# Ternary feed-forward weights made on ScalarE inside a convolution stage, and their turning joined to the turning back of x

### What does this kernel compute?

```python
def _act_quant(a):
    scale = QB / jnp.clip(jnp.max(jnp.abs(a), axis=-1, keepdims=True), 1e-05)
    q = jnp.clip(jnp.round(a * scale), -QB, QB) / scale
    return _ste(a, q)

def _weight_quant(w):
    s = jnp.clip(jnp.mean(jnp.abs(w)), 1e-05)
    q = jnp.clip(jnp.round(w / s), -1.0, 1.0) * s
    return _ste(w, q)

def _bitlinear(x, w):
    return jnp.einsum('bsd,od->bso', _act_quant(x), _weight_quant(w))
...
x = x + _L0_xattn_ref(ctx_2048, ctx_2048, _layernorm(x, axis=-1), L0_xattn_ssm_kernel, L0_xattn_D, 8)
x = x + _L0_ffn_ref(_layernorm(x, axis=-1), L0_ffn_norm_w, L0_ffn_w_gv, L0_ffn_w_out)
```

### Which lines change?

`ssm_attention` now also prepares both weights. During heads 0 to 11 ScalarE takes the sum of magnitudes of one 1 MB chunk per head; the sums pass through DRAM to all partitions, VectorE makes both scales after head 13, and during heads 14 to 25 ScalarE makes one chunk per head ternary, which is stored to DRAM as bf16. `transpose_out` loads these chunks again, turns them between the batches of x, ScalarE evicts them, TensorE reads the convolution's result in place of a copy, and VectorE takes the statistics batch by batch. Both `ternary_weight` stages are gone. Some buffers share one arena. In the diff `...` stands for what is left out, mostly removed lines that the listing above has.

```diff
@@ -117,14 +120,30 @@
 ROWS = HD0 + WRAPPED
+    def __init__(self, buf):
+        self.buf, self.at = buf, 0
+    def __call__(self, *shape):
+        n = math.prod(shape)
+        v, self.at = self.buf[:, self.at:self.at + n], self.at + n
+        names = "abcd"[:len(shape)]
+        return v.rearrange(f"p ({' '.join(names)}) -> p {' '.join(names)}", **dict(zip(names, shape)))
...
-def ssm_attention(nc, kpad, qT, cT):
...
+W1C, W2C = F1 // P // 4, F2 // L
+WC = W1C + W2C
+def ssm_attention(nc, kpad, qT, cT, arena, gv, wo, tern, sums_out, scales):
     NB4 = LT * B
+    TOTAL_H, TERN_H = 14, 16
     with Stage(nc, "ssm") as st:
...
+        cut = Cut(arena)
+        strip, kw, qw = cut(2, L), cut(2, NB4, WRAP), cut(2, NB4, WRAP)
+        kv, terms = cut(2, LT, B * ND * HD0), cut(2, B, ROWS * HD0)
...
+        wf, wqf = st.sb("wf", [P, 2, 4, L]), st.sb("wqf", [P, 4 * L])
+        wq, wide = wqf[:, :].bitcast(BF16).rearrange("p (s i d) -> p s i d", s=2, i=4), wqf[:, 0:WC * P]
+        sums, tot, rs = st.sb("sums", [P, WC]), st.sb("tot", [P, 2]), st.sb("rs", [P, 2])
...
@@ -272,23 +302,75 @@
         @block.sync
         def _(sp):
...
+            def strip_in(h):
+                sp.wait_ge(strip_free, h + 1)
+                src = kpad[h:h + 1, 1:1 + L]
+                src = bass.AP(tensor=src.tensor, offset=src.offset, ap=[[1, P], [1, L]])
+                sp.dma_start(strip[:, h % 2, :], src).then_inc(sl[h % 2], 16)
+            def weight_in(c, used, value):
+                if value > 0:
+                    sp.wait_ge(used, value)
+                if c < W1C:
+                    src = gv[4 * c * P:4 * (c + 1) * P, :].rearrange("(i p) d -> p i d", p=P)
+                else:
+                    src = wo[(c - W1C) * P:(c - W1C + 1) * P, :].rearrange("p (i d) -> p i d", d=L)
+                sp.dma_start(wf[:, c % 2, :, :], src).then_inc(w_loaded[c % 2], 16)
+            for h in range(H0):
+                strip_in(h)
+                if h < WC:
+                    weight_in(h, sum_done, h - 1)
+                if h == WC:
+                    sp.wait_ge(sum_done, WC)
+                    for lo, hi in ((0, W1C), (W1C, WC)):
+                        dst = sums_out[0:1, lo * P:hi * P].rearrange("a (p c) -> (a p) c", p=P)
+                        sp.dma_start(dst, sums[:, lo:hi]).then_inc(sum_out, 16)
+                if h == WC + 1:
+                    sp.wait_ge(sum_out, 32)
+                    src = sums_out[0:1, :]
+                    sp.dma_start(wide, bass.AP(tensor=src.tensor, offset=src.offset, ap=[[0, P], [1, WC * P]])).then_inc(wide_in, 16)
+                if TERN_H - 2 <= h < TERN_H - 2 + WC:
+                    c = h - TERN_H + 2
+                    weight_in(c, tern_done, c - 1)
+                if TERN_H < h <= TERN_H + WC:
+                    c = h - TERN_H - 1
+                    sp.wait_ge(tern_done, c + 1)
+                    sp.dma_start(tern[c], wq[:, c % 2, :, :].rearrange("p i d -> p (i d)")).then_inc(tern_out[c % 2], 16)
+            for slot in range(2):
+                sp.wait_ge(tern_out[slot], 16 * WC // 2)
         @block.scalar
         def _(act):
...
+            def windows(h):
+                for src, dst, free, done in ((cT, kw, kw_free, kw_done), (qT, qw, qw_free, qw_done)):
+                    act.wait_ge(free, h + 1)
+                    nc.scalar.copy(dst[:, h % 2, :, 0:HD0], head(src, h)).then_inc(done, 1)
+                    nc.scalar.copy(dst[:, h % 2, :, HD0:WRAP], head(src, h)[:, :, 0:WRAP - HD0]).then_inc(done, 1)
+            def magnitudes(c):
+                act.wait_ge(w_loaded[c % 2], 16 * (c // 2 + 1))
+                nc.scalar.activation(wq[:, c % 2, :, :], wf[:, c % 2, :, :], ACT.Abs, accum_out=sums[:, c:c + 1]).then_inc(sum_done, 1)
+            def ternary(c):
+                act.wait_ge(w_loaded[c % 2], 16 * (WC // 2 + c // 2 + 1))
+                if c == 0:
+                    act.wait_ge(rs_done, 1)
+                    act.wait_ge(biased, 2)
+                if c >= 2:
+                    act.wait_ge(tern_out[c % 2], 16 * (c // 2))
+                w = wf[:, c % 2, :, :]
+                k = int(c >= W1C)
+                nc.scalar.activation(w, w, ACT.Identity, scale=rs[:, k:k + 1], bias=up[:, 0:1]).then_inc(rounded, 1)
+                act.wait_ge(rounded, c + 1)
+                nc.scalar.activation(wq[:, c % 2, :, :], w, ACT.Sign, bias=down[:, 0:1]).then_inc(tern_done, 1)
+            for h in range(H0):
+                windows(h)
+                if h < WC:
+                    magnitudes(h)
+                if TERN_H <= h < TERN_H + WC:
+                    ternary(h - TERN_H)
...
+            nc.vector.memset(up[:, :], ROUND).then_inc(biased, 1)
+            nc.vector.memset(down[:, :], -ROUND).then_inc(biased, 1)
             nc.vector.memset(terms[:, :, :, :], 0.0).then_inc(cleared, 1)
             dve.wait_ge(cleared, 1)
+            def scale():
+                dve.wait_ge(wide_in, 16)
+                ch = Chain(dve, total)
+                nc.vector.tensor_reduce(tot[:, 0:1], wide[:, 0:W1C * P], AX.X, ALU.add)
+                ch.step(nc.vector.tensor_reduce(tot[:, 1:2], wide[:, W1C * P:WC * P], AX.X, ALU.add))
+                for k, n in enumerate((W1C, W2C)):
+                    ins = nc.vector.tensor_scalar(scales[k][:, :], tot[:, k:k + 1], 1.0 / (n * P * 4 * L), 1e-5, ALU.mult, ALU.max)
+                ch.step(ins)
+                for k in range(2):
+                    ins = nc.vector.reciprocal(rs[:, k:k + 1], scales[k][:, :])
+                ins.then_inc(rs_done, 1)
             body(0, 0, first=True)
             body(1, 1)
...
+            with dve.Fori(1, TOTAL_H // 2) as g:
+                body(2 * g, 0)
+                body(2 * g + 1, 1)
+            scale()
+            with dve.Fori(TOTAL_H // 2, H0 // 2) as g:
                 body(2 * g, 0)
                 body(2 * g + 1, 1)
             add(H0 - 1, LT - 1)
-def transpose_out(nc, x, qT, X, ident):
...
+def transpose_out(nc, x, qT, X, ident, identb, tern, w1T, w2T, norm):
+    XS = 4
+    FIRST = 2
     with Stage(nc, "tout") as st:
...
+        norm = norm(st)
...
         @block.sync
         def _(sp):
...
+            def x_in(n):
+                if n >= XS:
+                    sp.wait_ge(x_done, CT * (n - XS + 1))
+                sp.dma_start(xin[:, n % XS, :, :], x[n].rearrange("(t p) l -> p t l", p=P)).then_inc(xl[n % XS], 16)
+            def w_in(c):
+                if c >= 2:
+                    sp.wait_ge(w_done, 2 * (c - 1))
+                sp.dma_start(wq[:, c % 2, :, :], tern[c].rearrange("p (i d) -> p i d", d=L)).then_inc(wl[c % 2], 16)
+            for n in range(B):
+                x_in(n)
+                if n < 2:
+                    w_in(n)
+                if 0 <= n - FIRST - 1 and n - FIRST + 1 < WC:
+                    w_in(n - FIRST + 1)
+        @block.tensor
+        def _(pe):
+            def batch(n):
+                for t in range(CT):
+                    if n >= 2:
+                        pe.wait_ge(x_done, CT * (n - 2) + t + 1)
+                    for lt in range(LT):
+                        i = nc.tensor.transpose(pt[CT * (n % 2) + t][:, lt * P:(lt + 1) * P], qT[:, lt, n, t * P:(t + 1) * P], ident[:, :])
+                    i.then_inc(t_done, 1)
+            def weight(c):
+                pe.wait_ge(wl[c % 2], 16 * (c // 2 + 1))
+                for half in range(2):
+                    if c >= 2:
+                        pe.wait_ge(w_out, 2 * (c - 2) + half + 1)
+                    for j in range(2):
+                        for k in range(4):
+                            i = nc.tensor.transpose(pw[2 * (c % 2) + half][:, j, k, :], wq[:, c % 2, 2 * half + j, k * P:(k + 1) * P], identb[:, :])
+                    i.then_inc(w_done, 1)
+            for n in range(B):
+                batch(n)
+                if 0 <= n - FIRST < WC:
+                    weight(n - FIRST)
         @block.scalar
         def _(act):
...
         @block.vector
         def _(dve):
...
+            for n in range(B + 1):
+                if n < B:
+                    dve.wait_ge(xl[n % XS], 16 * (n // XS + 1))
                     for t in range(CT):
                         dve.wait_ge(t_done, CT * n + t + 1)
...
+                        nc.vector.tensor_tensor(at(X, CT * n + t), pt[CT * (n % 2) + t][:, :], xin[:, n % XS, t, :], ALU.add).then_inc(x_done, 1)
+                if n > 0:
+                    dve.wait_ge(x_done, CT * n)
+                    norm.tile_stats(dve, CT * (n - 1), n - 1, group=CT)
+            norm.finish_vector(dve)
...
         constants(nc, ident, identb)
         X = sb("X", [P, NT, L])
...
+        with (nc.sbuf_tensor("arena", [P, ARENA], F32) as arena, nc.sbuf_tensor("res0", [P, NT], F32) as res0,
+              nc.sbuf_tensor("res1", [P, NT], F32) as res1, nc.sbuf_tensor("s1", [P, 1], F32) as s1,
+              nc.sbuf_tensor("s2", [P, 1], F32) as s2):
```

(121 more changed lines are left out.)

### What did one profiled run look like?

The page is one execution under the profiler, slowest core; times in us unless marked ns, Lnnn a source line. Parts: engine busy times, 40 slices in busy tenths (PEclk is TensorE's granted clock), DMA queues, the critical chain, the costliest instruction groups (busy, mean ns, idle before and its releaser), DMA issues. The chain is left out here.

```text
span 3086.9 us, 39445 instructions
## 1 busy us (share of the span) xinstructions
PE 2405.8 (78%) x10762; PEld 1137.9 (37%) x10796; DVE 1921.4 (62%) x3784; ACT 1158.5 (38%) x1598; POOL 1241.1 (40%) x1609
## 2 busy tenths in 40 slices
PE   5999983378788846998999999998985667289982
PEld 4666652233333321222222222222221445155551
DVE  7888886578888865666666666666661344144441
ACT  5111113533333311555555555555554211023320
POOL 3667650034433313233333333333312567555552
PEclk8999995599999967999999999999997777699996
DMA  6000006298000005455555555655521453399997
GB/s 227 21 23 21 24 27 204 101 302 255 0 0 0 0 21 104 85 103 106 109 114 100 101 110 106 108 108 98 97 54 58 178 228 117 107 269 284 279 262 156
DMA packets 247181, 359.83 MB, mean 117 GB/s; under 512 B 35828, under 2 KB 143860, under 8 KB 245536
## 3 DMA queue, kind: packets, MB, share of 16 engines
q1 hardware_dynamic: 196832, 250.82, 33.4%
q0 software_dynamic: 50240, 107.80, 14.0%
HBM read 195.83 MB, written 195.81 MB: 127 GB/s over the span
## 5 line engine op out<-in xcount | busy, mean ns | idle before, releaser
L1205 DVE TENSOR_REDUCE att_mx<-att_pm 128x1 f32<-128x512 f32 x1024 | 641.3, 685 | 405.1 <-PE att_pm L1401 400.3
L1320 ACT ACTIVATE att_pT<-att_pex 128x1024 f32<-128x1024 f32 x512 | 525.3, 1029 | 461.2 <-PE att_pex L1435 461.1
L1401 PE MATMUL att_pm<-att_ks,att_qs 96*128 96x512 bf16 x1024 | 403.1, 395 | 77.7 <-DVE att_mx L1205 39.6
L1435 PE MATMUL att_pex<-att_qs,att_ks 99*128 99x512 bf16 x1024 | 384.7, 383 | 5.7 <-DMA att_qs<-att_mrow 4.0
L363 PE MATMUL ssm_y<-ssm_kv,ssm_strip 128*128 128x320 f32 x1280 | 354.2, 436 | 30.2 <-POOL ssm_kv L306 29.7
L363 PEld LDWEIGHTS ssm_y<-ssm_kv,ssm_strip 128*128 128x128 f32 x1280 | 241.8, 191 | 142.4 <-POOL ssm_kv L306 45.3
L1234 POOL TENSOR_TENSOR att_pad<-att_zero 128x1 f32<-128x1 f32 x112 | 21.4, 191 | 670.8 <-ACT att_on L1293 552.5
L1418 PE MATMUL att_pav<-att_pT,att_va 128*32 128x512 f32 x2048 | 270.3, 605 | 15.6 <-ACT att_on L1293 13.8
L1401 PEld LDWEIGHTS att_pm<-att_ks,att_qs 96*128 96x128 bf16 x1024 | 99.4, 97 | 487.9 <-DVE att_mx L1205 414.9
L1531 POOL DMA_INDIRECT slot_rows<-route_xr,route_target x192 | 186.6, 972 | 95.3 <-issue 57.1
L822 ACT ACTIVATE ffn_th<-ffn_pg,ffn_chalf 128x512 f32<-128x512 f32 x128 | 88.0, 688 | 283.1 <-PE ffn_pv L874 215.8
(11 more groups left out here) (255 smaller groups left out, 4035.7 us busy)
## 6 DMA issues: line engine op xcount, KB each, us to landing
slot_rows<-ffn_blank SPq DMA_DIRECT2D x8, 4616.0 KB, 45.2
moe_xg<-slot_rows SPq DMA_DIRECT2D x64, 577.0 KB, 11.4
qk_parts<-att_prt SPq DMA_DIRECT2D x64, 384.0 KB, 2.5
att_qs<-qk_parts SPq DMA_DIRECT2D x192, 128.0 KB, 4.4
att_ks<-qk_parts SPq DMA_DIRECT2D x192, 128.0 KB, 7.7
weighted<-att_on POOLq DMA_DIRECT2D x64, 256.0 KB, 4.7
moe_wu<-in_L_ffn_w_up SPq DMA_DIRECT2D x64, 256.0 KB, 8.9
tin_xin<-in_x SPq DMA_DIRECT2D x16, 512.0 KB, 5.6
```

The lines of the kernel that those rows point to most:

```text
L1205: nc.vector.tensor_reduce(mx[:, c:c + 1], pm[c % 2][:, :], AX.X, ALU.max).then_inc(S["mx_out"], 1)
L1320: nc.scalar.activation(pT[:, u % 2, h, :, :], pex[h % 2][:, :, :], ACT.Exp, scale=SCALE).then_inc(S["ex_out"], 1)
L1401: nc.tensor.matmul(pm[c % 2][:, :], qs[0:KS, s, j, q * P:(q + 1) * P], ks[0:KS, s, j, :], start=True, stop=True).then_inc(S["mx_mm"], 1)
L1435: mm = nc.tensor.matmul(pex[h % 2][:, k, :], ks[0:KS + PARTS, s, GH * (u // 2) + h, key * P:(key + 1) * P], qs[0:KS + PARTS, s, GH * (u // ...
```

### How fast was the old version?

| what | value |
|---|---|
| time, median of 3 runs | 3094.76 us (3092.22 to 3096.63) |
| the profiled execution's own time | 3088.55 us |
| its span in the profile | 3086.9 us |
| busy in the span: TensorE, VectorE, ScalarE, GpSimd | 2405.8, 1921.4, 1158.5, 1241.1 us |
| TensorE clock granted, mean | 0.911 of full speed |

### What was predicted before the run?

GpSimd's idle stretch between convolution and feed-forward net lies on the path: 148 us becomes 75 us (4.9 start, 61 batches, 8 finish, 1 barrier), saving 73 us. Less 3 us in the convolution, net 70 us: 3025 us, range 3011 to 3042.

### Did it help?

Faster: a run takes 2.7% less time than it did.

| | before | changed |
|---|---|---|
| time, median | 3095.05 us (3092.22 to 3096.63) | 3011.36 us (3008.62 to 3014.49) |
| ratio, 95% interval | | 0.9731 (0.9714 to 0.9748) |
| convolution: start of GpSimd's first to start of its last addition into qT | 374.2 us | 372.6 us |
| the same for VectorE's sums into qT | 374.2 us | 374.1 us |
| GpSimd's last addition into qT begins at | 456.9 us | 457.8 us |

The change saves 83.7 us of the median. In the two profiles 86.0 us are there when the feed-forward net begins. The spans differ by 76.8 us only; the profile of before was 6 us faster than the median of its runs, that of the changed kernel was not.

The account below looks back on a forecast made before the run.

Parts of the forecast that it names:

- price in the convolution: Convolution: VectorE's scales and the start cost 3 us; ScalarE's moved passes fit into the heads.
- batches of the new stage: New stage: twelve batches with a chunk at 3.9 us on TensorE, four at 3.5 us on VectorE, together 61 us.
- TensorE's 1.97 us for a batch and 1.9 us for a chunk: New stage: TensorE's time per batch and weight chunk, 3.9 us in the twelve batches that carry a chunk.
- VectorE's small operations: New stage: about 1 us per batch, beside two additions (1.29 us) and two statistics (1.24 us), 3.5 us together.
- The other terms of the stretch: New stage besides its batches: first addition after 4.9 us, last statistics and finish about 8 us, barrier 1 us.
- The step that windows are double buffered and ScalarE has time in every head: Convolution: ScalarE, busy 14%, gets 71 us of passes; 2 to 4 us per head fit into about 11.6 us.
- the reserve: Convolution: room for ScalarE's added 2 to 4 us per head within a head of about 11.6 us.
- The strongest way to the other side: Convolution: ScalarE's passes and load waits delay each head's windows, 71 + 70 us land there, about 3165 us; slower: chance 0.03.
- The load waits it counted: Convolution, in the way to 3165 us: ScalarE's waits for weight loads, some 2.9 us per chunk, 24 times, 70 us.

### Why was the prediction right, and where its terms were off?

The main cause of the 83.7 us is that the preparation of the ternary weights left the path. Before, GpSimd idled 147.9 us between the convolution and the feed-forward net, while x was turned back and then both weights were loaded, summed, rounded and turned, one stage after the other. Now it idles 61.0 us. The price in the convolution is about 1 us: its last addition into qT begins at 457.8 us, against 456.9 us before, and VectorE's sums into qT span 374.1 us, against 374.2 us. The prediction had this mechanism, with 3025 us and a range from 3011 us. The measured 3011.36 us lies inside by 0.4 us, less than the runs can tell apart, so that it lies inside is luck.

**The batches of the new stage were the term that was mis-sized.** The prediction had 61 us for them, with TensorE setting the pace at 3.9 us in twelve of sixteen, and 3.5 us of VectorE in the others. They took 48.4 us, 16 times 3.02 us (first additions at 463.1 us, end of the additions' turn at 511.5 us). Two steps failed. TensorE's 1.97 us for a batch and 1.9 us for a chunk were read from stretches where the granted clock was 0.50; in the new stage it was 1.00 from 470 to 505 us, and they became 1.25 and 1.07 us (1.04 to 1.25 us for a batch). And VectorE's small operations, put at 1 us a batch, take about 0.5 us: the additions occupy 1.2 us of the 3.02 us, the statistics 1.8 us with all that belongs to them. So VectorE sets the pace and TensorE lies under it. With TensorE's turning of the weights left out the kernel took 3014.24 us, not less than the 3011.36 us of the changed kernel. There the clock was 0.50 from 470 us on, and VectorE still did not wait for TensorE, only longer for x.

**The other terms of the stretch.** The start was 5.0 us (predicted 4.9), the last statistics and the finish 6.6 us (predicted 8), the barrier 1.0 us (predicted 1). With 48.4 us this makes 61.0 us.

**The price in the convolution was about 1 us instead of 3 us.** The first matmul there starts 1.7 us later than before, and half of this is made up by the end; TensorE is busy 93 to 94% in both kernels. The step that windows are double buffered and ScalarE has time in every head held. With 71 us more of passes, and the store of each finished chunk moved ahead of the next load, the kernel took 3010.27 us.

**But the reserve was not where the prediction saw it.** It weighed 2 to 4 us of ScalarE against a head of 11.6 us. The same 71 us of passes in the order of the change cost 24.8 us in the convolution and gave 3031.89 us. What counts is a ring: in SyncE's queue the store of a chunk stands behind a load that waits for the passes of the next chunk, and the passes after that wait for the store. The timeline of the changed kernel shows one turn of it:

```profile
317.14 2.00 ACT L366 ACTIVATE ssm_wqf<-ssm_wf,ssm_down 128x2048 bf16<-128x2048 f32 x1
...
319.17 0.38 SPq L318 DMA_DIRECT2D ssm_wf<-in_L_ffn_w_gv  x1
...
319.60 0.50 SPq L339 DMA_DIRECT2D ternary<-ssm_wqf  x1
...
326.24 0.62 ACT L348 COPY arena<-qT 128x512 f32<-128x512 f32 x1 [6.28 <-DVEq L490]
...
327.07 2.10 ACT L364 ACTIVATE ssm_wf<-ssm_wf,ssm_up,ssm_rs 128x2048 f32<-128x2048 f32 x1
```

The next passes begin 7.9 us after these have ended, behind window copies that waited for VectorE. With doubled passes the same gap, set by the store, was 7.5 us. So by an estimate from these two traces the ring of the change needs 4.1 + 7.5 = 11.6 us, as long as a head: it fits with nothing to spare. ScalarE's own waits from 250 to 400 us, where the store held it once, for 0.2 us, and SyncE's in the same stretch fit this:

```profile
ACT ssm_wf L364 <- DMA ternary<-ssm_wqf: 0.2, 1, 0.2
...
SPq L318 <- ACT ssm_wqf L366: 65.6, 10, 7.6
```

In the Trainium skill, "DMA: Bandwidth & Descriptors", section "Anatomy of one DMA — SWDGE (gpsimd) path", which is about transfers that GpSimd issues, a semaphore wait of a DMA is served on the issuing sequencer before dispatch. The trace agrees for SyncE's queue: it stood 65.6 us in ten waits at the load of L318, and the store behind it left 0.4 us after that load (319.17 and 319.60 us).

**The strongest way to the other side**, ScalarE's work landing in full in the convolution at 3165 us, did not come. The load waits it counted did: ScalarE waited 56.2 us for weight loads under the convolution, in 11 waits, and they cost at most the 0.9 us by which its end comes later. (It had put them at 2.9 us a chunk; in the kernel before ScalarE waited 28.8 us for the loads of 12 chunks, 2.4 us each.) The passes are a matter of dose: tripled they gave 3077.51 us, with 63.9 us more in the convolution.

**What the joining itself is worth.** With the weights still made in the convolution, but x turned back first and the weights and statistics after it, the stretch was 68.6 us instead of 61.0 us and the time 3012.48 us. VectorE does the same operations in both orders. Of the 7.6 us, 3.3 us are waits for x and 2.3 us a wait of the finish for ScalarE, which evicts the last chunks. Some 79 of the 87 us that the stretch lost are there without it.

**Left open.** The prediction took the later stages as unchanged. From its first operation to its last update the feed-forward net took 506.6 us before and 510.2 us after; 1.2 us of this are there by the first update of X, and from 25 to 35 us after the net's start the granted clock was 0.66, against 0.83 before. That the clock is the cause was not shown. From the net's last update to the end of the span the profiles have 1975.2 us before and 1980.8 us after. Neither was traced further. Each is about as large as the uncertainty of the saving, some 5 us either way; the difference between the 86.0 us at the net's start and the 83.7 us of the medians is smaller.

### What carries over to other kernels?

Work that needs only inputs can be put under an earlier stage whose engine waits. In this case it was all but free as long as every ring through it closed within that stage's period: add up passes, queue order and landing of the store, not just the busy time of the engine. In a queue that serves in order, issue a store that is ready ahead of a load that must wait. When stages are joined, sum the work of each engine over the whole stage, and work out TensorE's part at both levels of the clock, since the fuller stage may be granted the other one.

### What did the runs show of the hardware?

The granted clock differed between two forms of one stage that VectorE paces: it was 1.00 (2.4 GHz) from 470 to 505 us where TensorE had 320 turnings, and 0.50 (1.2 GHz) from 470 us on where it had 128 of them, in stretches of 61.0 and 64.5 us. The eight turnings of a float32 batch took 1.04 to 1.25 us at the one and about 1.97 us at the other level. A store of 512 KB from SBUF to DRAM held its buffer for about 7 us from issue to release (322.39 to 329.44 us), with a load of 1 MB issued 0.4 us ahead of it. With doubled passes ScalarE waited 49.9 us in all for such stores, and not at all when each was issued ahead of the load that waits for the next passes.
